# A decoder layer for two sequences per core: the engines' order of stages written out, the first loads on two queues, the lambda steps behind the first residual sum

## The chip, the cores and the metric

The kernel runs on all 8 cores of one Trainium2 chip. Each core computes two of the 16 sequences, called A and B; the cores exchange nothing. The metric is the device time in microseconds of the slowest core. A verdict of faster or slower needs 2%. Engines: PE (TensorE) multiplies, DVE (VectorE), ACT (ScalarE) and POOL (GpSimd) work elementwise, SP issues transfers.

## What is computed

For each sequence (112 rows of 256), all in float32, three blocks with a layer norm each:

```
x = LN(x + linear_attention(x))           # 16 heads, 64 features elu(.)+1, then LN, gelu MLP 256-1024-256, LN
x = LN(x + differential_attention(x, ctx))# ctx 375 rows; out = a1 - lam * a2, row rms, Wp
#   lam = exp(sum(lq1*lk1)) - exp(sum(lq2*lk2)) + 0.8 - 0.6*exp(-1.2)
x = LN(x + ffn(x))                        # causal attention (16 heads, 4 kv heads, rope), then 8 experts:
#   h = rmsnorm(x); top 2 of 8 by softmax(h @ gate); sum_e w_e * (silu(h @ w1_e) * (h @ w3_e)) @ w2_e
```

All 8 experts are computed for each sequence and weighted with 0 where they are not among the two.

## The kernel before

Everything stays on the chip between blocks; only weights, x, ctx and the result are transferred. The work of a sequence is cut into named **stages** of one engine each: `A.qk0` to `A.qk3` (queries and keys, PE), `A.v`, `A.kf0`/`kf1` and `A.qf0`/`qf1` (features, PE), `A.kf_neg`, `A.kf_exp`, `A.qf_neg`, `A.qf_exp` (ACT), `A.kv`, `A.at`, `A.atT`, `A.wo` (the linear attention, PE), `A.sum1` to `A.x1` (residual sum and norm on DVE, with `x_bias` and `root1` on POOL), `A.h0` to `A.h3`, `A.gelu0`/`gelu1`, `A.w2_0` to `w2_3` (the MLP), `A.xq`. Beside these run the keys of ctx (`ctxT`, `xk`, `xv`, `ks`), then the cross attention in two passes, one for each softmax over the 16 heads: row maxima (`stack`, `first`, on DVE `mx`), and the softmax (`scores`, `exp`, `values`, `pv0_sb`, `pv1_sb`), then the tail (`out0`, `out1`, `adT`, `wp`), the causal part (`h1T`, `cqkv`, `cs`, `cpT`, `cpv`, `cwo`, `x4`, `ss2`, `rms2`, `h2n`, `h2T`, `lg`), and the experts `m0` to `m15`: 8 for A, 8 for B, each `up0` to `up3`, `th`, `hg`, `gu`, `down0`, `down1`, `acc`. Each engine takes its stages strictly in one written order; between engines only semaphores count. B's work is interleaved with A's so that one covers the other's waits.

**What sets the order.** Tables (lines 92 to 162) give each stage its engine, an estimated duration and what it follows; `timetable` (line 253) plays a list schedule over them with one hop time for all pairs of engines, arrival times for loads (`ARRIVES`, line 239) and urgencies, and returns `ORDER`, and `IDLE`: where it expects PE to wait longer than 0.35 us, PE transposes the identity a counted number of times, a **filler** (`warm`, L1224 in the profile, L1217 in the changed kernel), whose result nobody reads. `pipeline` calls the stage generators of each engine in that order.

**Loads.** All loads of the start stand on SP's queue (lines 529 to 550): x of A, w_qkv for q and k, then, behind a wait for POOL, eight pieces of proj, x of B, w_qkv for v, ctx of A, WkT, WvT, the row vectors (ROW, 805 KB, one row broadcast to 112 partitions), ROPE, B1, w_outT, w1T, w2T, WqT and four more. `rows_loaded` counts ROW, ROPE and B1 together: who needs a row vector waits for all three. POOL waits for it ahead of `A.x_bias`, and DVE in the stage `lam0`. ctx of B is issued from ACT's queue in `A.ctxT_sb`.

**The lambda steps**: `init` (L869 to L878, the selection matrices), `lam0` (L881, L883), `lam1` on ACT (L717), `lam2` (L886 to L891). Their code on DVE:

```
yield "lam0"
dve.wait_ge(rows_loaded, ROWS_LOADED)
dve.tensor_tensor(LPR[:], LQK[:, 0::2, :], LQK[:, 1::2, :], ALU.mult).then_inc(lam_step, 1)
```

`B.v_sb` (L935, the second time) copies B's values out of PSUM; `B.kf0` on PE (`PD_RAW,HT`, 128x512 the second time) waits for it, as PSUM is needed again.

Of the kernel before, what the change touches and what calls it, by code (L numbers as in the profile page):

```python
# [251 lines left out]

def timetable(**ways):

    needs = {}
    for way in ways.values():
        last = {}
        for k, (stage, engine, us, *follows) in enumerate(way):  # L260
# [1402 lines left out]
```

## Time and profile before

| | us |
|---|---|
| median of 3 runs | 247.69 (245.78 to 248.81) |
| the profiled execution's own time | 249.09 |
| its span, core 2, the slowest | 247.3 |
| spans of the eight cores | 241.1 to 247.3 |
| PE busy on core 2 | 230.2 (93%) |
| DVE, ACT, POOL busy | 125.8, 87.4, 43.9 |

The span of a core runs from its first to its last instruction; the time of the execution is 1.8 us more than the longest span. Every core runs the same program. PE is the busiest engine, so what matters is what makes it wait or run at the lower clock, and in the page's row of the granted clock (tenths of full speed, 40 slices of 6.2 us) one place stands out, the fifth and sixth digit (24.7 to 37.1 us):

```profile
PEclk9999579999999999999999999999999999999998
DMA  4699710000016940510000150552600000794000
```

### The profile page before, as it was taken

How to read it: one execution, taken by the hardware profiler on the slowest of the kernel's cores; microseconds unless marked ns; L12 is line 12 of the kernel's file. 1: busy time of each engine (PE TensorE's matmuls, PEld its weight loads, DVE VectorE, ACT ScalarE, POOL GpSimd, SP SyncE). 2: the span in 40 equal slices, each digit the busy share in tenths (PEclk: the TensorE clock that was granted, in tenths of full speed). 3: DMA queues.
4: the chain of work that ended last, by engine and by line, in shares of the span. 5: the costliest groups of instructions: out<-in, count | busy, mean ns of one | idle time of the engine just before them, and what ended most of it. 6: DMA issues, size and time to landing. Idle time of an engine off the chain costs nothing.

```text
span 247.3 us, 4363 instructions; the slowest of 8 cores (241.1 to 247.3 us)
## 1 busy us (share of the span) xinstructions
PE 230.2 (93%) x1788; PEld 186.9 (76%) x1788; DVE 125.8 (51%) x299; ACT 87.4 (35%) x170; POOL 43.9 (18%) x92
## 2 busy tenths in 40 slices
PE   5993999999999979999998989999999999999992
PEld 3883669876987556687654679887899999999981
DVE  0223246065895945879884175468146444222432
ACT  2061315443156886416559721125322000001000
POOL 8502102023000120052314043226020001000001
PEclk9999579999999999999999999999999999999998
DMA  4699710000016940510000150552600000794000
GB/s 111 148 267 309 228 34 1 0 3 1 3 26 229 335 176 3 210 47 0 3 1 0 33 227 0 183 220 109 254 3 0 3 0 20 264 337 166 4 0 19
DMA packets 9276, 24.58 MB, mean 99 GB/s; under 512 B 1546, under 2 KB 5816, under 8 KB 7848
## 3 DMA queue, kind: packets, MB, share of 16 engines
q1 hardware_dynamic: 8876, 23.91, 29.0%
q10 hardware_dynamic: 380, 0.38, 0.4%
q8 instruction: 14, 0.23, 0.3%
q14 instruction: 6, 0.05, 0.1%
HBM read 24.07 MB, written 0.23 MB: 98 GB/s over the span
## 4 chain that ended last, share of the span: by engine, by line
PE 79%; ACT 5%; DMA 5%; DVE 4%; SPq 3%; issue 1%; POOL 1%; POOLq 0%
PE psum L1215 41%; PE psum L1557 11%; DMA B<-in_b 5%; PE psum L1416 5%; PE psum L1441 4%; PE psum L1454 3%; PE psum L1224 3%; PE psum L1373 3%; PE psum L1504 2%; ACT QS L794 2%; PE psum L1229 1%; SPq L536 1%; PE psum L1483 1%; PE psum L1514 1%; ACT STAGE L805 1%
## 5 line engine op out<-in xcount | busy, mean ns | idle before, releaser
L1215 PE MATMUL psum<-TT,FF_RAW 128*128 128x112 f32 x320 | 37.9, 275 | 0.0
L1215 PEld LDWEIGHTS psum<-TT,FF_RAW 128*128 128x128 f32 x320 | 37.4, 192 | 0.4
L1018 DVE TENSOR_REDUCE MX<-psum 112x1 f32<-112x375 f32 x64 | 31.2, 537 | 3.1 <-PE psum L1416 2.9
L816 ACT ACTIVATE TH<-psum 128x448 f32<-128x448 f32 x16 | 8.7, 544 | 54.9 <-PE psum L1215 54.9
L1189 DVE SCALAR_TENSOR_TENSOR HG<-TH,psum 128x448 f32<-128x448 f32 x16 | 9.9, 620 | 35.0 <-ACT TH L816 35.0
L805 ACT ACTIVATE STAGE<-psum 125x448 f32<-125x448 f32 x48 | 24.0, 545 | 8.2 <-PE psum L1441 7.5
L1215 PEld LDWEIGHTS psum<-TT,IN_RAW 128*128 128x128 f32 x160 | 20.6, 206 | 2.4 <-DMA IN_RAW<-in_w_qkvT 1.0
L1215 PE MATMUL psum<-TT,IN_RAW 128*128 128x112 f32 x160 | 21.2, 290 | 1.1 <-DMA IN_RAW<-in_w_qkvT 0.6
L1416 PE MATMUL psum<-KS,QS 128*112 128x376 f32 x64 | 21.2, 391 | 0.1
L1441 PE MATMUL psum<-QS,KS 128*125 128x448 f32 x48 | 16.9, 406 | 0.5 <-ACT STAGE L805 0.4
L1215 PEld LDWEIGHTS psum<-TT,LATE_RAW 128*128 128x128 f32 x128 | 15.5, 192 | 1.7 <-issue 1.5
L1215 PE MATMUL psum<-TT,LATE_RAW 128*128 128x112 f32 x128 | 15.9, 275 | 0.0
L634 POOL TENSOR_TENSOR SM<-SM,EPSV 112x1 f32<-112x1 f32 x10 | 1.9, 191 | 75.8 <-DVE SM L904 55.6
L1224 PE MATMUL psum<-ident 128*128 128x128 f32 x90 | 13.7, 291 | 1.6 <-POOL ident L594 1.6
L1416 PEld LDWEIGHTS psum<-KS,QS 128*112 128x112 f32 x64 | 10.5, 175 | 5.6 <-DVE MX L1018 3.4
L1224 PEld LDWEIGHTS psum<-ident 128*128 128x128 f32 x90 | 11.3, 149 | 2.1 <-POOL ident L594 1.6
L794 ACT ACTIVATE QS<-psum,HEADS 32x448 fp32r<-32x448 f32 x16 | 9.1, 613 | 10.2 <-PE psum L1422 10.2
L1013 DVE TENSOR_TENSOR QS<-psum,HEADS 128x448 fp32r<-128x448 f32 x16 | 9.3, 620 | 6.2 <-PE psum L1215 6.2
L1454 PE MATMUL psum<-STAGE,XV 125*32 125x112 f32 x384 | 12.3, 263 | 0.0
L1454 PEld LDWEIGHTS psum<-STAGE,XV 125*32 125x32 f32 x384 | 8.7, 109 | 3.9 <-issue 2.5
L1441 PEld LDWEIGHTS psum<-QS,KS 128*125 128x125 f32 x48 | 8.3, 187 | 3.4 <-ACT STAGE L805 2.9
L706 POOL TENSOR_SCALAR VE<-MV 112x1 f32<-112x1 f32 x2 | 0.4, 192 | 58.8 <-DVE MV L1203 58.8
(201 smaller groups left out, 381.3 us busy)
## 6 DMA issues: line engine op xcount, KB each, us to landing
FF_RAW<-in_w13P SPq DMA_DIRECT2D x6, 1024.0 KB, 5.9
IN_RAW<-in_w13P SPq DMA_DIRECT2D x3, 1024.0 KB, 6.0
LATE_RAW<-in_w13P SPq DMA_DIRECT2D x2, 1024.0 KB, 4.8
PD_RAW<-in_e_w2P SPq DMA_DIRECT2D x3, 512.0 KB, 6.9
KV_RAW<-in_e_w2P SPq DMA_DIRECT2D x3, 512.0 KB, 6.8
CTX_RAW<-in_e_w2P SPq DMA_DIRECT2D x3, 512.0 KB, 7.1
FF_RAW<-in_w1T SPq DMA_DIRECT2D x1, 1024.0 KB, 12.2
FF_RAW<-in_w2T SPq DMA_DIRECT2D x1, 1024.0 KB, 16.8
```

The lines of the kernel that those rows point to most:

```text
L794: ins = act.activation(QS[n % 2][maxrows, :, j, :], MB[u][2][maxrows, 0:G * S].rearrange("p (g q) -> p g q", g=G), ACT.Copy, scale=HEADS[m ...
L805: act.activation(PT[g % 2][:, kc, :], SB[u][c][k % len(SB[u][c])][0:KT, 0:G * S], ACT.Exp).then_inc(pt_sb, 1)
L816: act.activation(TH[q % 2][:], PM[:, 2 * (q % 2), 0:EC * S], ACT.Tanh, scale=0.5).then_inc(tanh_sb, 1)
L1013: dve.tensor_tensor(qs[:, g], MB[u][g % 2][:, 0:S].unsqueeze(1).to_broadcast([P, G, S]), HEADS[:].unsqueeze(2).to_broadcast([P, G, S]), AL ...
L1018: dve.tensor_reduce(MX[:, h:h + 1], MB[u][h % 3][0:S, 0:SK], AX, ALU.max, negate=True).then_inc(mx, 1)
L1189: dve.scalar_tensor_tensor(HG[q % 2][:], TH[q % 2][:], 1.0, gate, ALU.add, ALU.mult).then_inc(hg_sb, 1)
L1215: ins = pe.matmul(o, l, r, start=(t == 0), stop=(t == len(parts) - 1))
L1224: pe.transpose(PM[:, 3, 0:P], ident[:], ident[:])
L1416: pe.matmul(MB[u][h % 3][0:S, 0:SE], qs[:, g, j, :], KS[u][:, c, g, :], start=True, stop=True).then_inc(s_ps, 1)
L1441: pe.matmul(banks[k % len(banks)][0:KT, 0:G * S], KS[u][:, c, g, kc * KT:(kc + 1) * KT], QS[n % 2][:, g].rearrange("p j q -> p (j q)"), st ...
L1454: ins = pe.matmul(PM[Q * j:Q * (j + 1), 3, g * S:(g + 1) * S], XV[u][:, kc, at:at + Q], PT[g % 2][:, kc, j * S:(j + 1) * S], start=(kc == ...
L1557: ins = pe.matmul(PS[0:S, q % 2, 0:D], GU[q % 2][:, f * S:(f + 1) * S], weights[:, f, :], start=(f == 0), stop=(f == EC - 1))
```

## The change

It has four parts.

1. **Order.** `timetable` no longer chooses. `MERGE` writes out, for each engine, from which of twelve ways (A's keys, A's linear part, ...) the next stage is taken; `timetable` only puts these lines on one time axis, with a hop time for each pair of engines, to place fillers. Some estimates and `ARRIVES` are changed; those numbers now act on the fillers alone.
2. **Loads.** x of B, w_qkv for v, ctx of A, WkT and WvT are issued at the very start from ACT's queue; on SP w_outT goes ahead of ROW. `A.h0` waits for w1T alone, `w2_0` for w2T, `A.xq0` for WqT, `A.wp` for the other four.
3. **Lambda.** `init`, `lam0`, `lam1`, `lam2` stand behind `A.x1`. As `init` waited for all of POOL's constants, `A.v_sb` now does.
4. **Small moves.** 8 fillers instead of 5 in each of the two batches at the start; `acc0` waits for `h2n`.

```
-def timetable(**ways):
+def timetable(ways, merge):
...
+MERGE = {
+    "PE":
+    "lLlllLLllLlllklLLkllkllkLlLlkkLLlkllllkllllkLkLkLlLllKLKmmLmKmKmmmLmLmKmmKmmmKmmLmKmmLmKLmmmLmKmLmmKmmLmsmmLmsmsmsmsmsssmmsms"
...
+    "DVE":
+    "lLlllllLllklllllccckLLlllllllLlLLLlmmLmLLLmLmmKmmmmmmmmKmmmmmmmmmmmmmmmmmmmLmLmLmLmLmLmLmmmLmmLmmmmrmmmmmmmmmmmrmmmmmrmrmrrrm"
...
             sp.wait_ge(pool_set, 2)
             proj = io["proj"].rearrange("(c r) d f -> r d c f", c=2)
             for r in range(H // 2):
                 sp.dma_start(PD[HD * r:HD * (r + 1), :, F * r:F * (r + 1)], proj[r]).then_inc(pd_loaded, 16)
-            sp.dma_start(X[1][:], io["x"][1, :, :]).then_inc(x_loaded[1], 16)
-            sp.dma_start(W["w_qkvT"][:, :, 2 * D:3 * D], w_qkv[:, :, 2 * D:3 * D]).then_inc(v_loaded, 16)
-            load_ctx(sp, 0)
-            sp.dma_start(W["WkT"], chunked(io["WkT"])).then_inc(wk_loaded, 16)
-            sp.dma_start(W["WvT"], chunked(io["WvT"])).then_inc(wv_loaded, 16)
+            sp.dma_start(W["w_outT"], chunked(io["w_outT"])).then_inc(out_loaded, 16)
             sp.dma_start(ROW[:], io["rows"].rearrange("(a n) -> a n", a=1).to_broadcast([S, len(ROWS) * D + HD + len(LAMBDAS) * XD])
                          ).then_inc(rows_loaded, 16)
+            sp.dma_start(B1[:], io["b1"]).then_inc(rows_loaded, 16)
             sp.dma_start(ROPE[:], io["rope"]).then_inc(rows_loaded, 16)
-            sp.dma_start(B1[:], io["b1"]).then_inc(rows_loaded, 16)
-            sp.dma_start(W["w_outT"], chunked(io["w_outT"])).then_inc(out_loaded, 16)
-            for n in ("w1T", "w2T"):
-                sp.dma_start(W[n][:], chunked(io[n])).then_inc(ffn_loaded, 16)
...
-                pool.wait_ge(s.x4_sb, u + 1)
+                pool.wait_ge(s.h2_sb, u + 1)
...
+            act.dma_start(X[1][:], io["x"][1, :, :]).then_inc(x_loaded[1], 16)
+            act.dma_start(W["w_qkvT"][:, :, 2 * D:3 * D], w_qkv[:, :, 2 * D:3 * D]).then_inc(v_loaded, 16)
+            load_ctx(act, 0)
+            act.dma_start(W["WkT"], chunked(io["WkT"])).then_inc(wk_loaded, 16)
+            act.dma_start(W["WvT"], chunked(io["WvT"])).then_inc(wv_loaded, 16)
             pipeline(keys, linear, maxima, softmax, tail, causal, nothing, constants, gates=gates)
...
                 yield f"{AB[u]}.v_sb"
+                if not u:
+                    dve.wait_ge(pool_set, POOL_SET)
...
-                    warm(5)
+                    warm(8)
```

A letter of `MERGE` is a way: k, K the keys of A, B; l, L the linear part; m the maxima, s the softmax, r, R tail and causal part, c the lambda steps, g the experts, n, N the last norm.

**DVE, the start.** Rows name line, operation, output and inputs; VA0, VA1 are `v_sb` of A and B, big0 the features of A, FOLD to ONEROW `init`, LPR and LSUM `lam0`, LAM and ROW `lam2`. Before:

```order
L932 COPY TT0<-psum1 128x224
L932 COPY TT1<-psum1 128x224
L869 TENSOR_REDUCE FOLD<-ident 128x32
L873 CAST sel<-FOLD 128x32 x6
L874 TENSOR_REDUCE HEADS<-FOLD 128x4
L876 TENSOR_REDUCE HEADS<-FOLD 32x4
L878 TENSOR_REDUCE ONEROW<-FOLD 32x1
L935 COPY VA0<-psum0 112x16x16
L939 SCALAR_TENSOR_TENSOR big0<-psum1,big0 112x1024
L881 TENSOR_TENSOR LPR<-ROW 112x16
L883 TENSOR_REDUCE LSUM<-LPR 112x2
L943 SCALAR_TENSOR_TENSOR big0<-psum0,big0 128x896
L935 COPY VA1<-psum1 112x16x16
L886 SCALAR_TENSOR_TENSOR LAM<-LEXP 112x1
```

After, from `B.v_sb` (VA1) to `A.xv_sb` (XV0); X10 is `A.x1`:

```order
L947 TENSOR_SCALAR SM0<-psum1 112x16
L928 COPY VA1<-psum1 112x16x16
L950 RECIPROCAL SM0<-SM0 112x16
L953 TENSOR_TENSOR T0<-psum1,SM0 112x256
L911 TENSOR_TENSOR KHL<-psum0,KHL 128x752
L961 TENSOR_TENSOR T0<-psum1,XN0 112x256
L892 BN_STATS SM0<-T0 112x6
L895 BN_AGGR SM0<-SM0 112x2
L966 SCALAR_TENSOR_TENSOR XN0<-T0,SM0,ROW 112x256
L970 SCALAR_TENSOR_TENSOR X10<-XN0,SM0,ROW 112x256
L860 TENSOR_REDUCE FOLD<-ident 128x32
L864 CAST sel<-FOLD 128x32 x6
L865 TENSOR_REDUCE HEADS<-FOLD 128x4
L867 TENSOR_REDUCE HEADS<-FOLD 32x4
L869 TENSOR_REDUCE ONEROW<-FOLD 32x1
L872 TENSOR_TENSOR LPR<-ROW 112x16
L874 TENSOR_REDUCE LSUM<-LPR 112x2
L877 SCALAR_TENSOR_TENSOR LAM<-LEXP 112x1
L880 TENSOR_SCALAR ROW<-ROW 112x16
L882 TENSOR_SCALAR ROW<-ROW 112x256
L915 COPY XV0<-psum0 125x2x16x16
L915 COPY XV0<-psum0 125x16x16
```

The wait for the row vectors (in LPR) stood between `A.kf_sb` and `A.qf_sb`, with `B.v_sb` behind it; now everything of the linear attention of A and `B.v_sb` stand ahead of it, and the first DVE instruction that needs them is `A.sum1` (T0 from psum1 and XN0).

**ACT, ahead of A's gelu** (big1 from psum0 is `B.qf_neg`, big1 from big1 `B.qf_exp`, TT0 `x1T_sb`, HT0 gelu). Before:

```order
L745 ACTIVATE TT0<-psum1 128x224
L732 ACTIVATE KHL<-psum0 128x752
L765 ACTIVATE big1<-psum0 128x896
L768 ACTIVATE big1<-big1 128x896
L745 ACTIVATE TT0<-psum1 128x224
L778 ACT_TABLE_LOAD
L778 ACTIVATE HT0<-psum1,B1 128x112 x8
L739 ACTIVATE KS0<-psum0,ONEROW 128x752 x3
```

After:

```order
L731 ACTIVATE TT0<-psum1 128x224
L745 ACTIVATE big1<-psum1 112x1024
L748 ACTIVATE big1<-big1 112x1024
L731 ACTIVATE TT0<-psum1 128x224
L703 ACTIVATE LEXP<-LSUM 112x2
L751 ACTIVATE big1<-psum0 128x896
L754 ACTIVATE big1<-big1 128x896
L764 ACT_TABLE_LOAD
L764 ACTIVATE HT0<-psum1,B1 128x112 x8
L725 ACTIVATE KS0<-psum0,ONEROW 128x752 x3
```

`x1T_sb` stood behind `B.qf_neg` and `B.qf_exp`, right ahead of the table load; now it stands ahead of `lam1` (LEXP), `B.qf_neg` and `B.qf_exp`, and the table load comes behind all four.

**PE, the entry to the experts** (QS1,KS1 are `B.scores1`, XV1 `B.values1`, f_woT `A.cwo`, PV1 `B.out1`, XN0 `A.h2T`, gateT `A.lg`, FF1_RAW `m0.up`). Before:

```order
L1229 MATMUL psum1<-ident,T0 128x112 x2
L1441 MATMUL psum0<-QS1,KS1 125x448 x2
L1441 MATMUL psum1<-QS1,KS1 125x448
L1454 MATMUL psum0<-STAGE,XV1 32x112 x12
L1215 MATMUL psum1<-f_woT,TT0 112x256 x2
L1454 MATMUL psum0<-STAGE,XV1 32x112 x12
L1466 MATMUL psum1<-ident,PV1 112x128 x4
L1224 MATMUL psum0<-ident 128x128 x6
L1229 MATMUL psum1<-ident,XN0 128x112 x2
L1224 MATMUL psum0<-ident 128x128 x5
L1215 MATMUL psum1<-gateT,TT0 112x8 x2
L1215 MATMUL psum0<-TT0,FF1_RAW 128x112 x16
```

After:

```order
L1222 MATMUL psum1<-ident,T0 128x112 x2
L1436 MATMUL psum0<-QS1,KS1 125x448 x2
L1436 MATMUL psum1<-QS1,KS1 125x448
L1208 MATMUL psum1<-f_woT,TT0 112x256 x2
L1449 MATMUL psum0<-STAGE,XV1 32x112 x12
L1436 MATMUL psum0<-QS1,KS1 125x448 x2
L1436 MATMUL psum1<-QS1,KS1 125x448
L1449 MATMUL psum0<-STAGE,XV1 32x112 x24
L1222 MATMUL psum1<-ident,XN0 128x112 x2
L1208 MATMUL psum1<-gateT,TT0 112x8 x2
L1461 MATMUL psum1<-ident,PV1 112x128 x4
L1208 MATMUL psum0<-TT0,FF1_RAW 128x112 x16
```

`A.cwo` moved ahead of two of the `values1`, the two batches of 6 and 5 fillers went, and `B.out1` now stands behind `A.lg`. Over the whole program the fillers behind the start go from 80 to 49 (in 14 and 10 batches).

## Rows read from the trace of the kernel before

**Rows 1.** Spans and mean granted clock of the cores.

```profile
core 1: 244.7 us, clock 0.986
core 2: 247.3 us, clock 0.976
core 3: 241.1 us, clock 0.989
```

**Rows 2.** Timeline, core 2, PE: start us, us, what xcount [idle before, releaser].

```profile
20.54 0.22 PE L1250 MATMUL psum<-ident,CTX_RAW 1*128 1x1 f32 x1
24.69 3.72 PE L1215 MATMUL psum<-PD_RAW,HT 128*112 128x512 f32 x4 [3.93 <-DVE VA L935]
...
41.60 3.80 PE L1215 MATMUL psum<-TT,FF_RAW 128*128 128x112 f32 x32
```

**Rows 3.** Timeline, core 2, DVE.

```profile
22.83 0.18 DVE L881 TENSOR_TENSOR LPR<-ROW 112x16 f32<-112x16 f32 x1 [5.53 <-DMA B<-in_b]
```

**Rows 4.** Stretches, core 2: PE, PEld, DVE, ACT, POOL busy, PEclk, DMA share, GB/s.

```profile
0.00:10.00 10.00, 7.02 (x30) 6.01 (x30) 0.39 (x1) 1.48 (x2) 8.52 (x32) 1.00 0.48 109
10.00:24.00 14.00, 10.27 (x69) 8.42 (x68) 4.37 (x16) 4.95 (x8) 1.12 (x2) 0.99 1.00 275
24.00:34.00 10.00, 9.31 (x26) 5.89 (x27) 4.47 (x11) 2.75 (x3) 1.67 (x3) 0.50 0.59 183
```

**Rows 5.** Timeline, core 3, PE.

```profile
5.19 2.85 PE L1215 MATMUL psum<-TT,IN_RAW 128*128 128x112 f32 x16
9.53 0.41 PE L1229 MATMUL psum<-ident,X 112*128 112x112 f32 x2 [1.48 <-DMA X<-in_x]
10.42 1.19 PE L1215 MATMUL psum<-TT,IN_RAW 128*128 128x112 f32 x4 [0.48 <-DVE TT L932]
...
22.86 1.94 PE L1215 MATMUL psum<-PD_RAW,HT 128*112 128x512 f32 x4 [0.70 <-DVE VA L935]
...
29.19 1.03 PE L1215 MATMUL psum<-IN_RAW,TT 128*112 128x256 f32 x4
...
34.62 0.99 PE L1215 MATMUL psum<-VA,big 112*128 112x34 f32 x8
35.44 3.80 PE L1215 MATMUL psum<-TT,FF_RAW 128*128 128x112 f32 x32
```

**Rows 6.** Stretches, core 3 (columns as in rows 4).

```profile
10.00:12.00 2.00, 1.58 (x6) 1.46 (x7) 1.56 (x11) 0.00 (x0) 0.00 (x0) 0.59 0.97 228
12.00:14.00 2.00, 2.00 (x6) 1.20 (x5) 0.42 (x1) 0.00 (x0) 0.00 (x0) 0.56 0.96 231
```

**Rows 7.** Timeline, core 1, PE, and its slow stretch (columns as in rows 4).

```profile
35.99 3.80 PE L1215 MATMUL psum<-TT,FF_RAW 128*128 128x112 f32 x32
...
48.00:52.00 4.00, 4.00 (x19) 3.17 (x18) 0.99 (x3) 1.80 (x3) 0.74 (x2) 0.50 0.01 2
```

**Rows 8.** DMA issues: out<-in, engine, count, KB each, us from issue to landing.

```profile
B<-in_b SPq DMA_DIRECT2D x1, 4.0 KB, 12.9
```

**Rows 9.** Timeline, core 2, PE: fillers of the gaps, and the entry to the experts.

```profile
107.67 2.46 PE L1224 MATMUL psum<-ident 128*128 128x128 f32 x21
...
143.54 0.65 PE L1466 MATMUL psum<-ident,PV 128*112 128x128 f32 x4 [0.78 <-ACT PV L808]
```

**Rows 10.** Timeline, core 2, ACT.

```profile
38.18 0.92 ACT L765 ACTIVATE big<-psum 128x896 f32<-128x896 f32 x1 [1.84 <-PE psum L1215]
39.13 0.95 ACT L768 ACTIVATE big<-big 128x896 f32<-128x896 f32 x1
40.98 0.36 ACT L745 ACTIVATE TT<-psum 128x224 f32<-128x224 f32 x1 [0.90 <-PE psum L1229]
...
43.66 1.09 ACT L778 ACTIVATE HT<-psum,B 128x112 f32<-128x112 f32 x4 [1.02 <-PE psum L1215]
```

**Rows 11.** Timeline, core 2, ACT, at the next table load.

```profile
80.45 1.28 ACT L805 ACT_TABLE_LOAD   x1
81.74 2.75 ACT L805 ACTIVATE STAGE<-psum 125x448 f32<-125x448 f32 x5
```

More of the change, by code:

```diff
@@ L160 @@
         ("sum4", "DVE", .34), ("stats4", "DVE", .34), ("mean4", "DVE", .08), ("rstd4", "Pool", .75), ("x3", "DVE", .32))
-LAMBDA = (("init", "DVE", 1.22), ("lam0", "DVE", .30), ("lam1", "ACT", .1), ("lam2", "DVE", .55))
+LAMBDA = (("init", "DVE", 1.22), ("lam0", "DVE", .30), ("lam1", "ACT", .1), ("lam2", "DVE", 1.27))
 def maxima_stages():
@@ new lines, in timetable @@
+def timetable(ways, merge):
+    engine = {stage: e for way in ways.values() for stage, e, *_ in way}
+    cost, after, queue = {}, {}, {}
+    for name, way in ways.items():
+        for k, (stage, e, us, *follows) in enumerate(way):
+            cost[stage] = us
+            after[stage] = {f: HOPS[engine[f], e] for f in (*(follows or [s[0] for s in way[max(k - 1, 0):k]]), *AFTER.get(stage, []))}
+            after[stage].update(FETCHED.get(stage, {}))
+            queue.setdefault((name, e), []).append(stage)
+    queue = {at: iter(stages) for at, stages in queue.items()}
+    line = {e: [next(queue[WAYS[c], e]) for c in letters] for e, letters in merge.items()}
+    assert not [stage for stages in queue.values() for stage in stages]
+    begin, end, free, at = {}, {}, dict.fromkeys(line, 0), dict.fromkeys(line, 0)
+    while len(end) < len(cost):
+        done = len(end)
+        for e, stages in line.items():
+            while at[e] < len(stages) and all(f in end for f in after[stages[at[e]]]):
+                stage = stages[at[e]]
+                begin[stage] = max([free[e], ARRIVES.get(stage, 0), *(end[f] + lag for f, lag in after[stage].items())])
+                free[e] = end[stage] = begin[stage] + cost[stage]
+                at[e] += 1
+        assert len(end) > done, [stages[at[e]] for e, stages in line.items() if at[e] < len(stages)]
+    order = [(begin[stage], k, stage) for stages in line.values() for k, stage in enumerate(stages)]
+    idle = {}
+    for before, stage in zip(line["PE"], line["PE"][1:]):
+        for k, (opens, closes) in enumerate(SPARE):
+            if end[opens] + .25 < end[before] and begin[stage] <= begin[closes] and begin[stage] - end[before] > GAP:
+                idle[f"idle{k}.{len(idle)}"] = int((begin[stage] - end[before] - GAP / 2) / TURN_US)
+                order.append((end[before], len(order), f"idle{k}.{len(idle) - 1}"))
+    return [stage for *_, stage in sorted(order)], idle
@@ L524, in load_ctx @@
             engine.dma_start(CTX, io["ctx"][b].rearrange("(k p) d -> p k d", p=KT)).then_inc(ctx_loaded, 16)
+        w_qkv = chunked(io["w_qkvT"])
         @block.sync
@@ L1369, in linear @@
                         yield f"{AB[u]}.w2_{f // 2}"
+                    if not u and f == 0:
+                        pe.wait_ge(w2_loaded, 16)
                     if f in (0, FC // 2):
```

119 lines of the change are left out of this document (42 added, 77 removed).

## The prediction

> **What bounds the kernel now.** I read the spans of the cores first, since the time is that of the slowest of eight that do the same. They spread from 241.1 to 247.3 us [rows 1], so something costs one core 6 us and another nothing. To find where, I looked in PE's timeline of each core for one event all have: the first of the 32 matmuls of `A.h0` to `A.h3`. It begins at 41.60 on core 2, at 35.44 on core 3 and at 35.99 on core 1 [rows 2, 5, 7]. From there to the end of the span is 247.3 - 41.60 = 205.7 on core 2 and 241.1 - 35.44 = 205.7 on core 3. So the whole spread of these two arises in the start, and the rest is a fixed program of 205.7 us. Core 1 is the exception: 244.7 - 35.99 = 208.7. The reader should see in its row that PE was busy all of 48 to 52 us at a granted clock of 0.50 [rows 7]: 3.0 us lost with no long wait ahead.
>
> What costs core 2 its 6 us is one wait. After 20.8 us PE stands 3.93 us until DVE has done L935, which is `B.v_sb` [rows 2]. DVE could not, because it stood 5.53 us ahead of LPR, the stage `lam0`, until the transfer of B1 landed at 22.8 [rows 3]; B1 had been issued 12.9 us earlier [rows 8]. Then comes the second bill: from 24 to 34 us the granted clock is 0.50 [rows 4], the lower of its two levels, 1.2 for 2.4 GHz. Ten us of work at half speed cost 5. On core 3 B1 landed sooner, PE waited 0.70 there [rows 5], and the clock fell less: 0.59 and 0.56 in 10 to 14 us, after a wait of 1.48 for x of B [rows 5, 6], which costs 0.82 + 0.88 = 1.7. The transfers themselves: the 16 DMA engines are 48% busy in the first 10 us, and fully busy at 275 GB/s from 10 to 24 [rows 4].
>
> **The change, part by part.**
>
> *The lambda wait.* It goes from ahead of `B.v_sb`. DVE's first need of a row vector is now `A.sum1`, behind `A.wo`. On core 3 `A.wo` begins at 29.19 [rows 5]; with the savings worked out below taken off, that is about 24, and `A.sum1` comes a microsecond later, at 25. B1 landed at 22.8 on core 2. In front of it now stands w_outT, 0.26 MB, which at 275 GB/s is 1.0 us; against that, five loads no longer wait behind SP's eight pieces of proj and start into engines that were half idle. I take a landing of 19 to 22, at worst 23.8: covered, by at least 1 us. What hides the wait is the linear attention of A; were the cover gone, `B.kf_sb` and `A.xv_sb` would be queued behind it on DVE and PE would starve as it did.
>
> *The start up to `A.h0`.* I go from core 3, 35.44, and take off: its waits 1.48 + 0.48 + 0.70 = 2.66 [rows 5]; its 1.7 of low clock in 10 to 14 us; 0.95, since its first 16 matmuls took 2.85 [rows 5] where 16 of `A.h0` to `h3`, with the same shapes, take 3.80 / 2 = 1.9 [rows 2] (on all cores PE's first matmuls take twice their later time; more fillers ahead and no gap should put that behind PE before these 16 begin); and `B.kv0`, 34.62 to 35.44, 0.82, which now stands behind `A.h3`. I add 0.8 for a later first matmul of w_qkv (5.19 there; now 8 more in the two filler batches and x of B's transposes, 0.41, stand ahead, and w_qkvT shares the engines), and 0.9 for new waits in an order that I can't prove free of them. 35.44 - 2.66 - 1.7 - 0.95 - 0.82 + 0.8 + 0.9 = **31.0**. Bounds: 30.1 with no new wait; 33.0 if w_qkvT lands 2 us later than on core 3 and PE waits for it. For the slowest core 31.0 is 10.6 sooner than 41.60.
>
> The DMA engines are 48% busy in the first 10 us [rows 4], which is why I let w_qkvT come hardly later. A rule of the Trainium skill speaks against that: DMAs issued by different engines run on the same 16 DMA engines and interleave, so a second queue saves issue time only (DMA: Bandwidth & Descriptors, Issuing engines are not separate DMA queues). Served in turn with as many bytes of ACT's, the 0.5 MB of w_qkvT would need 1.9 us more at 275 GB/s, and by that the sum would be 1.1 higher.
>
> *Lambda steps in their new place.* They cost DVE what they did, now between `A.x1` and `A.xv_sb`. PE has `xv2` and `A.h0` to `h3`, 3.80 [rows 2], before `ks0` needs DVE's result, so I count nothing there. ACT may be late: its gelu now comes behind `x1T_sb` 0.36, `lam1`, `B.qf_neg` 0.92, `B.qf_exp` 0.95 and the table load 1.28 [rows 10, 11]. Before, gelu waited 1.02 for PE with all of these done [rows 10]. Counted from the end of `x1T`: ACT's own work to the end of gelu0 (1.09) is 4.60, and `lam1` adds a wait for `lam0`, which stands behind the ten instructions of `init`, of at most about 1. PE's work up to `w2_0` is 3.80 and eight matmuls of `xv2` and `ks0`, at 0.12 and more each, so about 5.0. `w2_0` waits nothing at best and 0.9 at worst, with a hop; as `init` is long I take **+0.7**.
>
> The next exp function starts at 81.74, right where the table load of 80.45 and 1.28 ends [rows 11]. The Trainium skill (ScalarE: Activation LUTs, What ACT_TABLE_LOAD costs) gives 1.28 for the load too, but a drain of 1.38 besides, 2.66 in all. By that the sum would be 1.4 higher; the row shows no drain, and I go by the row.
>
> *The order behind `A.h0`.* The sum of PE's work is the same, so this is worth only what waits go. Fillers are put where PE would have waited; 21 of them took 2.46 us [rows 9], 0.117 each, which I take as 0.11 net of their overlap with the next. 31 fewer: **-3.4**. This holds if the order needs fewer; if it does not, the waits appear unfilled (a rival below). At the entry to the experts PE waited 0.78 for `pv1_sb` [rows 9]; now `h2T` and `lg` stand in that wait: **-0.8**. `B.kv0` comes in: +0.82. From the first expert on, PE has no gap in either order, and the final norm and the expert loads (each issued behind a `down` at least two experts ahead of its use) keep their places: 0. `acc0` is needed only by the first `acc`; POOL has time: 0. Bounds for the fillers' part: 0 (nothing gained) and -6.1 (half of the 49 left are not needed either, 2.7).
>
> *The sum*, against the profiled execution: span after `A.h0` 205.7 + 0.82 - 3.4 - 0.8 + 0.7 = 203.0; with 31.0, a span of 234.0; plus the 1.8 between span and time, 235.8. The profiled execution, 249.09, is 1.4 above the median of 247.69. I don't take that off: it differs in how late B1 landed, which the change removes. For waits of the new order that no row can show I add 0.6: **236.4**.
>
> **The rivals.**
>
> *A core falls to the low clock somewhere in the rest.* Core 1 did, at a cost of 3.0 us, and its row shows PE busy throughout [rows 7]. Before, a slower core 2 hid that; with all cores at 234 one such stretch on any of eight sets the time. 236.4 + 3.0 = **239.4**. For it: one core in eight did so. Against: seven did not.
>
> *The new order's waits take the fillers' place.* The written line is as strict as the old one, and durations behind it are estimates. Then the -3.4 and -0.8 fall away: **240.6**. For it: PE is already busy 93% of the span, so there is little for an order to win but the fillers. Against: the fillers of the old order stand where A's tail and B's maxima meet on DVE, and there the new one is another.
>
> *The change does not do what it says*: B1 lands no sooner relative to its first use, PE waits 1 to 4 us at `A.x1T` and the clock falls again, with 5 us. Everything else kept: **242 to 246**, within 2%. It begins at a landing later than 25.
>
> *Slower*: the same mechanism, deeper. Two queues share 275 GB/s, and ROW, B1 and ROPE stand behind w_outT on SP while ACT's 1.3 MB are served in turn. With d the delay of B1 past 25, PE loses d and 5 at the low clock. The rest of the change kept, 236.4 + 5 + d passes 252.6, which is 2% above the median, from d = 11.2 on, a landing at 36: **over 252.6**. Against it: the arrays up to B1, ACT's included, have 3.1 MB together, 11 us at 275 GB/s.
>
> **How the numbers follow.** Forecast 0.60 (its own range 233.5 to 238.5), low clock on one core 0.22, waits in place of fillers 0.10, no effect on the wait 0.06, slower 0.02. The first three are all under 242.7, which is 2% below the median and about what a measurement of this kernel can tell from no change: faster 0.92, within 2% 0.06, slower 0.02. The range 233.0 to 240.8 reaches down to the order's lower bound and up to the third case; it leaves out the fourth and fifth, half of the third and the ends of the others, some 0.18.
>
> **What would show it.** (1) DVE's `B.v_sb` with no wait for B, the LPR row behind `A.x1` without a DMA as its releaser. (2) `A.h0` to `h3` begin at 30 to 33 us on all cores, and the spans of the cores lie within 1.5 us unless one shows a stretch at 0.50. (3) No stretch at 0.50 between 10 and 35 us. (4) Gelu of A ends after PE is ready: a wait of `w2_0` for ACT's HT, 0 to 0.9. (5) From `A.h0` to the end 203 us. Wrong, if (2) holds and (5) stays at 205.7 or more, or if x, w_qkvT or the rows land late under the shared load.

## The result, and the profile after

The change made the kernel slower. Time after: 256.44 us, median of 4 runs (255.13 to 257.51); the ratio to before is 1.036, 95% interval 1.025 to 1.047. The forecast was 236.4 (233.0 to 240.8): wrong in sign, and 20 us off. The profiled execution took 257.51 us, with a span of 255.7. The ratios here and below leave out executions in which one die ran at a lower clock than the other, or that took over 1.5% more than the fastest of their kernel, while the medians below count all.

The spans of the cores, and PE's busy share and granted clock over the slowest span in 40 slices (9 is 90% or more):

```profile
core 2: 248.5 us, clock 0.959
...
core 5: 255.7 us, clock 0.953
```

```profile
PE   6649998999999999999879899999999999919992
...
PEclk9989999955999999999999999999999999986999
```

All cores are slower than any was before, core 2 included [rows 1], and on each PE has a stretch at half the granted clock (the "55" above). I look for the same event as ahead, the first of the 32 matmuls of `A.h0` to `A.h3`. Timeline of PE on core 2, with the first matmuls of w_qkv, the 32 and what stands behind them:

```profile
7.96 2.93 PE L1208 MATMUL psum<-TT,IN_RAW 128*128 128x112 f32 x24 [1.50 <-DMA IN_RAW<-in_w_qkvT]
...
31.74 3.72 PE L1208 MATMUL psum<-TT,FF_RAW 128*128 128x112 f32 x32
...
36.90 0.44 PE L1368 MATMUL psum<-FF_RAW,HT 128*112 128x256 f32 x1 [0.90 <-ACT HT L764]
```

The lambda part did what was forecast. `A.h0` begins at 31.74, not 41.60 [rows 2]. `w2_0` waits 0.90 for ACT's gelu (forecast 0.7, at worst 0.9). On DVE `B.v_sb` has no wait for B, and the LPR row stands behind `A.x1` without a wait. ACT waits 0.94 for `lam0`; further on the table load takes 1.28 and gelu begins right at its end. The drain of 1.38 that the Trainium skill (ScalarE: Activation LUTs, What ACT_TABLE_LOAD costs) adds does not show here either. DVE, then ACT, core 2:

```profile
23.34 0.41 DVE L928 COPY VA<-psum 112x256 f32<-112x256 f32 x1
...
31.97 0.15 DVE L872 TENSOR_TENSOR LPR<-ROW 112x16 f32<-112x16 f32 x1
```

```profile
32.36 0.20 ACT L703 ACTIVATE LEXP<-LSUM 112x2 f32<-112x2 f32 x1 [0.94 <-DVE LSUM L874]
...
34.37 1.28 ACT L764 ACT_TABLE_LOAD   x1
35.66 2.07 ACT L764 ACTIVATE HT<-psum,B 128x112 f32<-128x112 f32 x8
```

But from 31.74 to the end of the span there are 248.5 - 31.74 = 216.8 us; 203.0 had been forecast and 205.7 were there before. On core 5 it is worse at both ends: `A.h0` begins at 37.21, and 218.5 follow. Over the eight cores 215.4 to 220.2 follow. Three losses make this up.

**1. The expert load.** PE stands 4.03 us on core 2, 5.76 on core 5 (3.9 to 6.1 on all), ahead of expert 13's first product, until its weights land in CTX_RAW. Then those 32 matmuls take 6.1 to 6.7 instead of 3.72, since the clock is down. PE on core 2, PE on core 5, and stretches of core 5 (columns as in rows 4):

```profile
222.85 6.33 PE L1208 MATMUL psum<-TT,IN_RAW 128*128 128x112 f32 x32 [4.03 <-DMA CTX_RAW<-in_e_w2P]
...
230.74 3.72 PE L1208 MATMUL psum<-TT,FF_RAW 128*128 128x112 f32 x32
```

```profile
230.19 6.21 PE L1208 MATMUL psum<-TT,IN_RAW 128*128 128x112 f32 x32 [5.76 <-DMA CTX_RAW<-in_e_w2P]
```

```profile
224.00:228.00 4.00, 0.43 (x2) 0.01 (x1) 0.98 (x2) 0.00 (x0) 0.00 (x0) 1.00 0.91 305
228.00:232.00 4.00, 1.81 (x8) 1.81 (x9) 0.00 (x0) 0.00 (x0) 0.00 (x0) 0.55 1.06 317
```

SP's queue shows where the load comes from. Before, then after, both core 2: the store of A's result, and the load of CTX_RAW behind it:

```profile
205.93 0.35 SPq L560 DMA_DIRECT2D out<-T  x1
...
209.00 0.43 SPq L556 DMA_DIRECT2D CTX_RAW<-in_e_w2P  x1
```

```profile
215.64 0.35 SPq L546 DMA_DIRECT2D out<-T  x1
...
216.51 0.46 SPq L542 DMA_DIRECT2D CTX_RAW<-in_e_w2P  x1
```

Before, the store was out at 205.93 and the load then waited for its buffer, to 209.00. Now the store itself waits to 215.64, for the stage `A.out` on DVE, and the loads of three experts, held up behind it, go out within 3.3 us of each other. `A.out` is late because DVE's written string has it behind `m11.gu` instead of behind `m7.acc` (DVE, core 2):

```profile
213.08 0.62 DVE L1187 SCALAR_TENSOR_TENSOR GU<-HG,psum 128x448 f32<-128x448 f32 x1
213.62 0.42 DVE L1194 BATCH_NORM_STATS2 ST<-ACC 112x6 f32<-112x256 f32 x1
...
215.20 0.41 DVE L1199 TENSOR_SCALAR T<-ACC,MV,RSTD 112x256 f32<-112x256 f32 x1 [0.56 <-POOL RSTD L694]
```

**2. A stretch at half clock behind `A.h0`, on every core.** Core 2, stretches (columns as in rows 4):

```profile
40.00:44.00 4.00, 4.00 (x31) 3.00 (x29) 2.66 (x8) 1.78 (x2) 0.80 (x2) 0.98 0.00 0
44.00:48.00 4.00, 4.00 (x21) 3.25 (x21) 1.30 (x3) 0.56 (x2) 1.43 (x3) 0.50 0.01 2
48.00:52.00 4.00, 4.00 (x21) 3.66 (x21) 1.24 (x4) 0.93 (x2) 0.00 (x0) 0.50 0.00 0
52.00:56.00 4.00, 4.00 (x15) 2.56 (x15) 1.64 (x4) 1.15 (x2) 0.00 (x0) 0.50 0.00 0
56.00:60.00 4.00, 4.00 (x12) 2.31 (x13) 2.60 (x6) 0.00 (x0) 1.15 (x3) 0.82 0.00 0
```

Some 13 us at 0.50, the lower level of 1.2 GHz, begin at 44 us, with PE counted busy all the time, as core 1 showed before [rows 7]. On the other cores the stretch begins up to 7 us later, 12 to 14 us behind their `A.h0` as here, and is 10 to 14 us long.

**3. The start.** The two loads that PE needs first now take longer to land than before (core 2, before and after; median us from issue to landing in the last column):

```profile
IN_RAW<-in_w_qkvT SPq DMA_DIRECT2D x1, 512.0 KB, 4.7
...
PD_RAW<-in_proj SPq DMA_DIRECT2D x8, 8.0 KB, 2.5
```

```profile
IN_RAW<-in_w_qkvT SPq DMA_DIRECT2D x1, 512.0 KB, 6.7
...
PD_RAW<-in_proj SPq DMA_DIRECT2D x8, 8.0 KB, 5.9
...
B<-in_b SPq DMA_DIRECT2D x1, 4.0 KB, 7.6
```

B1 lands 7.6 us after its issue instead of 12.9 [rows 8], but w_qkvT takes 2.0 more and proj 3.4 more. Core 5 pays for it with two waits. Its proj pieces take 5.2 us at the median, but the last to land takes 10.1, and that one PE waits for:

```profile
7.49 2.93 PE L1208 MATMUL psum<-TT,IN_RAW 128*128 128x112 f32 x24 [1.47 <-DMA IN_RAW<-in_w_qkvT]
...
16.08 3.10 PE L1208 MATMUL psum<-PD_RAW,HT 128*112 128x512 f32 x4 [4.37 <-DMA PD_RAW<-in_proj]
```

The twelve matmuls behind that wait run at a granted clock of about 0.60 and cost another 1.7 us. The clock is also below 1.00 somewhere between 8 and 20 us on cores 0, 3 and 4, so the third sign of the prediction, no such stretch between 10 and 35 us, fails on four cores.

For the slowest core the sum is: `A.h0` 37.21 - 31.0 = 6.2 too late, and 218.5 - 203.0 = 15.5 too long behind it (5.76 of wait, 6.21 - 3.72 = 2.5 at low clock behind it, the rest of 7.2 mostly the stretch of point 2). 234.0 + 6.2 + 15.5 is the span of 255.7.

### The profile page after: what moved, and what is told of

It reads as the page before. It is cut to its first block, busy times and chain, and to the rows that moved or that the text cites. A ratio compares the mean times of both kernels' runs of the same rounds, so it can differ in the third digit from the quotient of the medians.

```text
span 255.7 us, 4316 instructions; the slowest of 8 cores (248.5 to 255.7 us)
## 1 busy us (share of the span) xinstructions
PE 232.8 (91%) x1763; PEld 189.1 (74%) x1763; DVE 125.0 (49%) x299; ACT 86.5 (34%) x170; POOL 43.7 (17%) x92
## 4 chain that ended last, share of the span: by engine, by line
PE 73%; DVE 9%; DMA 7%; ACT 3%; POOL 2%; issue 2%; SPq 2%; POOLq 0%; DVEq 0%
PE psum L1208 39%; PE psum L1554 9%; PE psum L1411 5%; PE psum L1436 4%; DMA PD_RAW<-in_proj 4%; PE psum L1449 3%; DMA CTX_RAW<-in_e_w2P 3%; PE psum L1368 3%; PE psum L1501 2%; PE psum L1222 2%; SPq L526 1%; PE psum L1217 1%; PE psum L1522 1%; PE psum L1480 1%; DVE SM L1103 1%
## 5 line engine op out<-in xcount | busy, mean ns | idle before, releaser
L1011 DVE TENSOR_REDUCE MX<-psum 112x1 f32<-112x375 f32 x64 | 31.8, 540 | 4.6 <-PE psum L1411 4.3
L1208 PE MATMUL psum<-TT,IN_RAW 128*128 128x112 f32 x160 | 21.9, 297 | 7.2 <-DMA CTX_RAW<-in_e_w2P 5.8
L1208 PEld LDWEIGHTS psum<-TT,IN_RAW 128*128 128x128 f32 x160 | 21.3, 212 | 8.2 <-DMA CTX_RAW<-in_e_w2P 6.2
L1208 PE MATMUL psum<-TT,LATE_RAW 128*128 128x112 f32 x128 | 15.3, 274 | 0.0
L1217 PE MATMUL psum<-ident 128*128 128x128 f32 x65 | 11.0, 312 | 1.6 <-POOL ident L580 1.6
L725 ACT ACTIVATE KS<-psum,ONEROW 128x752 fp32r<-128x752 f32 x8 | 7.1, 891 | 11.4 <-PE psum L1208 11.4
L731 ACT ACTIVATE TT<-psum 128x224 f32<-128x224 f32 x12 | 4.3, 357 | 18.1 <-PE psum L1222 18.1
L1217 PEld LDWEIGHTS psum<-ident 128*128 128x128 f32 x65 | 9.0, 165 | 1.9 <-POOL ident L580 1.6
```

The lines of the kernel that those rows point to most:

```text
L1011: dve.tensor_reduce(MX[:, h:h + 1], MB[u][h % 3][0:S, 0:SK], AX, ALU.max, negate=True).then_inc(mx, 1)
L1208: ins = pe.matmul(o, l, r, start=(t == 0), stop=(t == len(parts) - 1))
L1217: pe.transpose(PM[:, 3, 0:P], ident[:], ident[:])
```

## The experiments

Every ratio is to the kernel before on the same chip. My theory: two of the losses come of the written order, one through SP's queue and one through the fillers, and the third of the shared loads. The rivals stand in each expectation.

### The store ahead of the expert loads

`out_early` moves the two stages back in DVE's string:

```diff
 "DVE": ...
-RRRgRRRgRgRgRgRRgRgRRRggR gggggggngngggggggggggggNN
+(the two n stand directly behind the g of m7.acc, the rest as it was)
```

> The changed kernel (256.4 us) with one thing undone: in VectorE's order the two stages A.out_mv and A.out of the final norm stand right behind m7.acc again. Theory A (SyncE's queue): the store of the first batch waits for A.out and stands ahead of expert 13's loads on SP, so those loads start about 10 us too late; here PE's wait of 3.9 to 6.1 us for CTX_RAW at about 225 us is gone, and with it the stretch at a granted clock of 0.50 to 0.60 behind it: 247 to 249 us, spans 7 to 9 us shorter. Rival B (the loads are late because the DMA engines are shared or slower in the new order): the wait stays, 255 to 257 us.

Measured: 247.96 us, the median of ten; nine lie between 245.87 and 250.26 and one at 278.1. It has no ratio. The CTX_RAW wait is gone on all cores, and no clock falls behind 200 us. From `A.h0` to the end 208.7 to 211.3 are left. The SP rows of its core 2:

```profile
203.46 0.35 SPq L546 DMA_DIRECT2D out<-T  x1
...
206.04 0.43 SPq L542 DMA_DIRECT2D CTX_RAW<-in_e_w2P  x1
```

`store_last` leaves DVE alone and moves the store on SP:

```diff
-                if q == E + 5:
-                    store(0)
 ...
                 load_expert(q)
+            store(0)
             store(1)
```

> The changed kernel, VectorE's order untouched, but SyncE issues the store of the first batch behind the last expert's loads. Theory A (SyncE's queue alone makes the loads late): expert 13's loads go out as soon as their buffers are free, no wait for CTX_RAW at about 225 us, 247 to 249 us, equal to the kernel with the norm stages moved back within 1 us. Rival B (VectorE's later final norm itself costs time, by what stands behind it on VectorE): the wait is gone but 2 us or more stay, 250 to 253 us.

Measured: 246.97 us, ratio 0.991 (0.988 to 0.995), no wait for CTX_RAW. That DVE computes `A.out` 12 us later costs nothing; what costs is that SP stands behind it. In the changed kernel's trace that is the wait of 3.9 to 6.1 and 2.3 to 2.9 of half speed behind it, 6.5 to 8.7 us by core; between the medians it is 9.5. Rivals B of both runs fall.

### The stretch at half clock

`fill_more` only sets two filler counts, and nobody reads what the fillers compute:

```diff
 ORDER, IDLE = timetable(STAGES, MERGE)
+IDLE.update({'idle0.0': 8, 'idle0.1': 8})
```

> The changed kernel with 8 and 8 filler matmuls instead of 2 and 2 in the first two batches behind A.h0 (ahead of A.ks2 and A.ks3); 12 more, 1.3 to 1.4 us of work. Theory A (the stretch at a granted clock of 0.50 in 44 to 58 us, on every core, comes of the few and small matmuls there, ks and the stack, in which PE is counted busy but does little): the stretch is gone or half as long, 3 to 6 us less net, 250 to 253 us. Rival B (it comes of PE's wait of 0.90 us for gelu at 36 us, or of something else ahead): the stretch stays and the time is 257.5 to 258 us.

Measured: 251.09 us, ratio 1.010 (1.001 to 1.020). The stretch is gone on all eight cores; core 2, where after had 0.50:

```profile
44.00:48.00 4.00, 4.00 (x35) 3.18 (x33) 2.12 (x6) 0.89 (x1) 1.79 (x4) 1.00 0.01 2
48.00:52.00 4.00, 4.00 (x39) 3.60 (x39) 1.25 (x4) 2.02 (x5) 0.00 (x0) 1.00 0.00 0
```

The gelu wait is still 0.9, so it doesn't bring the fall by itself. Against the changed kernel's 1.036 the ratio is 0.026 lower, and the medians are 5.3 us apart, for 1.4 us more of work. The wait for CTX_RAW is still there, 6.10 on core 4. On core 3 the clock falls further on instead, to 0.85 and 0.72 in 84 to 92 us.

`old_few` asks the same of the old order. It is `before_lam` (below) with 2 and 2 fillers for 8 and 7:

```diff
+IDLE["idle0.0"] = IDLE["idle0.1"] = 2
```

> The kernel before_lam (243.8 us; the old stage order, lambda steps behind A.x1), with 2 and 2 fillers instead of 8 and 7 in the first two batches behind A.h0; 11 fewer, 1.2 us less work if PE keeps its clock. Theory A (the fillers alone keep the clock up there: where they are few, PE falls to 0.50 in either order): a stretch at 0.50 of 4 us or more somewhere in 44 to 62 us on most cores, 3 to 7 us lost, 245 to 250 us. Rival B (it takes the new order's sequence of ks, transposes and stack matmuls as well): clock 0.99 and more on most cores, 242 to 243.5 us.

Measured: 247.43 us, ratio 0.997 (0.990 to 1.004), 0.019 or some 4.7 us above `before_lam` with 1.2 us less to do. The two ran on different chips; the profiled executions are 3.3 us apart. Seven cores show a short fall (down to means of 0.53 to 0.78 over four microseconds in 44 to 56 us, and 207.1 to 207.9 from `A.h0` to the end instead of 205.7), core 5 a long one, with 210.2:

```profile
48.00:52.00 4.00, 4.00 (x15) 2.57 (x14) 0.80 (x2) 1.49 (x3) 0.02 (x1) 0.50 0.01 2
52.00:56.00 4.00, 4.00 (x16) 3.23 (x16) 1.34 (x5) 1.15 (x2) 1.49 (x3) 0.50 0.00 0
```

So few fillers bring the fall in either order. But theory A had wanted 4 us or more at 0.50 on most cores, and only three have it; in the new order the fall lasts 10 to 14 us on all eight. The fillers alone don't settle its length, and what in the order makes it longer wasn't tried.

### The three parts of the change apart

`before_lam`: the kernel before, with the lambda stages moved alone. `A.v_sb` takes over their wait for POOL's constants, as in the change.

```diff
+LAM = ["init", "lam0", "lam1", "lam2"]
+ORDER = [s for s in ORDER if s not in LAM]
+ORDER[ORDER.index("A.x1") + 1:ORDER.index("A.x1") + 1] = LAM
```

> The kernel before (248 us) with one part of the change alone: its own loads, fillers and stage order, but init, lam0, lam1 and lam2 stand right behind A.x1, as in the changed kernel. Theory A (the lambda wait is what costs a core its late A.h0, and its removal alone brings what is to be had at the start): PE's waits for B.v_sb of 0.7 to 3.9 us and the stretch at 0.50 behind them are gone, A.h0 begins at 34.5 to 35.5 us on every core, 205.7 us from there to the end, time 241 to 243 us (6 less than before). Rival B (another wait, for x of B, the rows or the gelu, takes its place): A.h0 at 36 us and later on some cores, 244 us or more.

Measured: 243.81 us, ratio 0.978 (0.976 to 0.980), at the edge of what 2% can tell. `A.h0` begins at 35.9 to 36.4 on seven cores and at 33.7 on core 0, 205.7 us follow on all, and no clock falls in the record. On core 2 `A.h0` comes 5.7 us sooner than before. Rows 2 to 4 put 8.9 there (3.93 of wait, 5 of low clock), but by 16 us PE is 2.2 later than it was before (15.90 and 13.74 for the first 16 `HT,PD_RAW` products).

Time and `A.h0` came out 0.8 and 0.9 behind theory A's ranges. The first 16 matmuls take 3.7 to 3.8 on every core, not core 3's 2.85 [rows 5], and on seven cores those behind them are slow too, to about 15 us, where core 0's are not. That is what parts core 0 from the others. The record has a granted clock of 1.00 for all. Core 0, then core 1:

```profile
6.04 3.68 PE L1222 MATMUL psum<-TT,IN_RAW 128*128 128x112 f32 x16 [0.76 <-DMA IN_RAW<-in_w_qkvT]
...
12.00 1.88 PE L1222 MATMUL psum<-PD_RAW,HT 128*112 128x512 f32 x4
```

```profile
6.08 3.75 PE L1222 MATMUL psum<-TT,IN_RAW 128*128 128x112 f32 x16 [1.00 <-DMA IN_RAW<-in_w_qkvT]
...
13.39 3.02 PE L1222 MATMUL psum<-PD_RAW,HT 128*112 128x512 f32 x4
```

`order_old`: the changed kernel's loads and lambda steps under the old order and fillers.

```diff
+ORDER = [...]   # before's order, lambda stages behind A.x1
+IDLE = {...}    # before's filler counts
```

> The changed kernel's loads, waits and its place of the lambda steps (behind A.x1), but with the stage order and the fillers of the kernel before on every engine. Theory A (both losses come from the written order behind A.h0; loads and lambda steps bring what was forecast): A.h0 begins at 31 to 34 us, no wait for CTX_RAW at 225 us, no stretch at 0.50 in 44 to 58 us, from A.h0 to the end 205 to 207 us, time 238 to 242 us. Rival B (the loads on two queues cost as much at the start as they bring, and the low clock at 44 us belongs to the moved lambda steps): a stretch at 0.50 stays, 244 to 249 us.

Measured: 248.52 us, ratio 0.996 (0.987 to 1.005). Behind `A.h0` it is as theory A has it on seven cores: 205.3 to 205.4, and neither of the two losses. Core 5 has 208.3, with the clock down in 44 to 56 us. The start is as rival B has it: `A.h0` at 34.8 to 38.7. PE's timeline of core 2:

```profile
8.65 3.76 PE L1297 MATMUL psum<-TT,IN_RAW 128*128 128x112 f32 x16 [2.70 <-DMA IN_RAW<-in_w_qkvT]
...
38.62 3.80 PE L1297 MATMUL psum<-TT,FF_RAW 128*128 128x112 f32 x32 [0.55 <-ACT TT L820]
```

Against `before_lam` it differs in the loads and their waits, and in the small moves (six more fillers at the very start, `acc0`). It is 0.018 in ratio, some 4.5 us, slower; the profiled executions are 2.0 apart, and the slowest `A.h0` comes 2.3 later. w_qkvT lands 5.9 to 7.4 us after its issue instead of 4.2 to 5.2. So the loads on two queues cost more than they bring in the old order; how much of it the six fillers are was not tried.

`both`: `out_early` and `fill_more` together, the edits of both.

```diff
+IDLE.update({'idle0.0': 8, 'idle0.1': 8})   # and A.out_mv, A.out behind m7.acc
```

> The changed kernel with the two stages of the final norm back behind m7.acc and with 8 and 8 fillers in the first two batches behind A.h0. Theory A (the two losses are independent): no wait for CTX_RAW, no stretch at 0.50 behind A.h0, 204 to 206 us from A.h0 to the end; A.h0 at 32 to 35 us as in the changed kernel: 239 to 242 us. Rival B (with one low stretch removed PE falls to 0.50 somewhere else, in 84 to 96 us above all, where single cores did): 243 to 245 us.

Measured: 242.58 us, ratio 0.973 (0.970 to 0.977), 0.6 above theory A's range. From `A.h0` to the end 205.0 to 205.1 on every core, and no clock falls there. Less the 12 fillers, 1.4, that is 203.6, where 203.0 had been forecast. `A.h0` begins anywhere from 31.4 to 35.1.

### The start

`both_actwait` holds four of ACT's five loads back until w_qkvT has landed; x of B still goes at once.

```diff
+            act.wait_ge(attn_loaded, 16)
             act.dma_start(W["w_qkvT"][:, :, 2 * D:3 * D], ...)
```

> The kernel of the run above (both), and ScalarE issues its five loads only once w_qkvT has landed. Theory A (ScalarE's loads share the DMA engines with w_qkvT and make it land 1 to 2.5 us later than before, with waits of 1.2 to 2.8 us for it, and behind the longer ones the first 24 matmuls take 4.5 to 5.5 us instead of 2.9): w_qkvT lands at 5.5 to 6.5 us, A.h0 begins at 30 to 32 us, 2 us less than both. Rival B (the loads held back, x of B and w_qkvT's third above all, then land too late for B.xT and A.v): a new wait of 1 us or more in 9 to 16 us, same time as both or slower.

Measured: 252.97 us, ratio 1.015 (1.011 to 1.020): rival B, and by far more than it said. Core 4:

```profile
6.86 2.93 PE L1210 MATMUL psum<-TT,IN_RAW 128*128 128x112 f32 x24 [1.25 <-DMA IN_RAW<-in_w_qkvT]
16.10 2.05 PE L1210 MATMUL psum<-IN_RAW,TT 128*112 128x256 f32 x4 [6.31 <-DMA IN_RAW<-in_w_qkvT]
...
26.21 0.89 PE L1244 MATMUL psum<-ident,CTX_RAW 125*128 125x125 f32 x3 [3.17 <-DMA CTX_RAW<-in_ctx]
```

w_qkvT came as hoped (first product at 6.3 to 7.1), so it is ACT's loads that hold it up. But held back, they land far too late, beside SP's w_outT, rows, w1T and w2T, which are needed later: the cure was the wrong one. ACT itself is held up as well: on core 4 it issues loads until 16.27 us, and only then begins its first table load.

`both_warm` leaves the loads and puts 22 fillers for 8 ahead of the first product.

```diff
-                    warm(8)
+                    warm(22)
```

> The kernel of the run before last (both) with 22 filler matmuls instead of 8 in the second batch at the very start, behind the transposes of x of A; loads untouched. 14 more, 1.6 to 3.3 us, in a time in which PE waits for w_qkvT anyway. Theory A (the first 24 matmuls of w_qkvT take 4.5 to 5.5 us where the gap ahead of them is long, since PE then runs them at half speed though the record shows a granted clock of 1.00): they take 2.9 us on all cores, the slowest cores gain 1.5 to 2.5 us, time 1 to 2 us less than both. Rival B (the fillers push the transposes' successors, the slowness is the weights still landing): the 24 matmuls stay at 4.5 to 5.5 us or the fillers end behind the landing and cost 1 us.

Measured: 241.99 us, ratio 0.968 (0.958 to 0.979), an interval too wide to part it from `both`. The traces do: the first 24 matmuls take 2.84 to 2.93 on all eight cores, where in `both` seven had 4.1 to 5.5. On two of those seven (cores 5 and 7) the record has a granted clock of 1.00 throughout, as the expectation says; on the other five it falls to between 0.50 and 0.55 in 8 to 12 us. Core 6, `both` and then `both_warm`:

```profile
9.20 4.56 PE L1209 MATMUL psum<-TT,IN_RAW 128*128 128x112 f32 x24 [3.06 <-DMA IN_RAW<-in_w_qkvT]
```

```profile
8.55 2.93 PE L1209 MATMUL psum<-TT,IN_RAW 128*128 128x112 f32 x24 [1.33 <-DMA IN_RAW<-in_w_qkvT]
...
13.39 1.97 PE L1209 MATMUL psum<-PD_RAW,HT 128*112 128x512 f32 x4 [0.60 <-DMA PD_RAW<-in_proj]
```

Much of the gain goes into a new wait for proj, 0.3 to 2.4 us on seven cores.

`one_queue` is `both` with four of ACT's five loads back on SP, behind proj and ahead of w_outT.

```diff
-            act.dma_start(... w_qkvT's third) ; load_ctx(act, 0) ; act.dma_start(... WkT) ; (... WvT)
+            sp.dma_start(... w_qkvT's third) ; load_ctx(sp, 0) ; sp.dma_start(... WkT) ; (... WvT)
             sp.dma_start(W["w_outT"], ...)
```

> The kernel both (the changed one with the final norm's stages back and 8 and 8 fillers; 242.6 us) with four of ScalarE's five loads issued by SyncE instead, behind proj as in the kernel before and still ahead of w_outT and the rows; only x of B stays on ScalarE's queue. Theory A (the second queue is what makes w_qkvT land 7.4 us after its issue instead of 4.7 to 5.1, and proj 6.6 us instead of 2.5, since the two queues share the DMA engines): w_qkvT takes 5.0 to 5.8 us, PE's wait for it falls from 0.8 to 3.1 us to under 1, no wait for proj, A.h0 at 30.5 to 32 us on every core, 239 to 241 us. Rival B (what is moved behind proj then lands too late for the new order: w_qkvT's third for A.v, or the rows for A.sum1): a wait of 1 us or more for IN_RAW, CTX_RAW or the rows, 242 us or more.

Measured: 240.06 us, ratio 0.968 (0.960 to 0.977). w_qkvT lands after 4.7 to 5.6, proj after 2.4 to 3.3, and `A.h0` begins at 31.0 to 32.2 on all cores, theory A. Rival B's waits come too, but seldom reach its 1 us: 0.3 to 1.0 for w_qkvT's third on five cores, 0.5 to 1.1 for ctx on four. Its core 5:

```profile
IN_RAW<-in_w_qkvT SPq DMA_DIRECT2D x1, 512.0 KB, 4.8
...
PD_RAW<-in_proj SPq DMA_DIRECT2D x8, 8.0 KB, 2.4
```

Two last runs add 14 fillers for 8, and `lam0`, `lam1` ahead of `init`. In `best_a` w_qkvT's third stands ahead of proj, in `best_b` behind it.

```diff
-LAMBDA = (("init", ...), ("lam0", ...), ("lam1", ...), ("lam2", ...))
+LAMBDA = (("lam0", ...), ("lam1", ...), ("init", ...), ("lam2", ...))
-                    warm(8)
+                    warm(14)
```

> Both, with these loads on SyncE too, but w_qkvT's last third issued ahead of proj instead of behind it; 14 fillers instead of 8 in the second batch of the start; and lam0, lam1 ahead of init, so that ScalarE does not wait for lam0. If the gelu's wait of 0.88 us comes of lam0 behind init, it is gone or under 0.3; if the cold start comes of a gap, the first 24 matmuls of w_qkvT take 2.9 us on most cores; if the loads in this order are never late, A.h0 is at 29.5 to 31.5 us and the time 237 to 239.5 us. Rival: the third ahead of proj delays proj's eight pieces, which PE then waits for as in both_warm (0.3 to 2.4 us): 240 to 242 us.

> As the run before (14 fillers, lam0 and lam1 ahead of init), but with w_qkvT's last third behind proj. 237.5 to 240 us. It is faster than the run before if proj's late landing is the dearer of the two, slower if A.v then waits for its weights at 10 us.

Measured: `best_a` 238.38 us, ratio 0.960 (0.953 to 0.967), and `best_b` 239.09, ratio 0.966 (0.959 to 0.973). In `best_a` PE waits at most 0.34 for w_qkvT, never for proj nor for gelu; `A.h0` begins at 29.8 to 31.0, and 204.1 or 204.2 follow on five cores, 0.9 less than in `both`: the gelu wait did come of `init` ahead of `lam0`. The other three cores fall once more and have 205.4 or 205.5; core 7:

```profile
84.00:86.00 2.00, 2.00 (x8) 1.58 (x8) 1.29 (x3) 1.40 (x3) 0.00 (x0) 0.68 0.00 0
86.00:88.00 2.00, 2.00 (x24) 1.50 (x26) 1.46 (x3) 1.11 (x3) 0.00 (x0) 0.50 0.00 0
```

`best_b` waits 0.4 to 1.5 for CTX_RAW on seven cores; the 0.3% between the two are too little to tell them apart. The kernel before itself ran anywhere from 244.6 to 256.7 us beside them, so the verdict by ratio stays unclear for `one_queue` and these two. But all six runs of `best_a`, 237.3 to 242.5, lie below the lowest of its eleven: by the ratio it is 4% faster than before, and its median is 2.5% below even that lowest run.

## Why the prediction was wrong, step by step

- *The lambda wait*: right. B1 was covered, and the part alone gives 0.978.
- *The start up to `A.h0`, 31.0*: near on cores 1 and 2 (31.75, 31.74), 2.5 to 6.2 short on the others. The near hits are luck in part: on core 2 the first product came 2.0 later than my 5.99, and the 0.9 that I had added for new waits stayed unused. The term that was mis-sized is "I add 0.8 for a later first matmul": w_qkvT took 1.1 to 3.3 us longer to land than on the same core before, and the first product began at 7.1 to 8.6 us instead of 5.19. I had taken engines 48% busy over 10 us for room. On core 2 that average is made of a DMA share of 0.70 and 0.69 in 2 to 6 us, in which w_qkvT is transferred, and 0.07 and 0.18 in the two microseconds on either side. The Trainium skill (DMA: Bandwidth & Descriptors, Issuing engines are not separate DMA queues) says that loads interleave whichever engine issues them. The traces agree: the estimate by it, 1.9 for w_qkvT, was the better one, and 2.0 was measured on core 2. proj, which I didn't cost, took 3.4 more there, and held PE 4.37 on core 5.
- *0.95 for the cold start*, "more fillers ahead and no gap": it fell with the same term. The gap was there, 0.7 to 2.8 us, and behind it the first 24 matmuls took 4.45 to 5.46 on four cores and 2.93 on the other four.
- *Lambda steps in their new place, +0.7*: right, 0.90 was measured.
- *The order behind `A.h0`, 203.0*: as the cost of the work right to 0.6 (203.6 in `both`, its 12 fillers taken off). One term of it was not gained: at the entry to the experts the wait of 0.78 is gone, but waits of 0.38 and 0.45 stand there in `both` on every core, so "-0.8" came to nothing.
- *"The expert loads keep their places: 0"*: the step that failed, 6.5 to 8.7 us by core. I said that each load is issued behind a `down` at least two experts ahead. I left out the `store` that stands ahead of expert 13's load on the same queue and waits for DVE, where `A.out` had moved.
- *31 fillers fewer, -3.4*: right as work and wrong as a saving. 12 of them keep the clock up, and without them `out_early` still has 5.1 to 6.6 us over the 203.6 on the cores that fall only there. I had put the low clock down as a rival of one stretch of 3.0 on one core, 0.22. It came on all eight, at about twice that price.

So both losses behind `A.h0` were things that I had set against no cost: a store that moved behind a wait, and work whose removal is free only while the clock stays. The loss at the start was a term that I had, at less than half its size, and proj, which I had not.

## What to carry to other kernels

When an order of stages is rewritten, take each stage that moved later and read who waits on its semaphore on every queue, the transfer queues first: one store in front of loads passes a harmless delay on to the engine that bounds the kernel. Don't count filler matmuls as pure cost; compare them stretch by stretch, and try the old numbers in the new order before the rest. Before a load goes to a second queue, look at how busy the DMA engines are in the very microseconds of the load that is needed first, not at an average. Here it paid to leave only x of B on the second queue and to keep the others on the first, behind w_qkvT and in order of use.
